# Relation rows of a graph kernel's scores: from ScalarE's SBUF copy to a PSUM operand of VectorE

## The edit

VectorE's relation add reads the relation rows in PSUM, where TensorE left them, and ScalarE's copy with its two SBUF buffers and its semaphore is gone. The relation rows and the turned sort pieces, which shared two double-buffered banks, get one bank each. TensorE picks the queries first and then the relation rows, which wait for the add of the step before. ScalarE's one-hots wait for the relation matmuls of three steps back instead of VectorE's multiply.

```diff
--- before.py
+++ after.py
@@ -32,7 +32,7 @@
 KV_RING = 5
 PICKS = 2
 HOTS = 3
-REL_LAG = 1
+FLIP_LAG = 1
 PIECES = 8
 PIECE = 256
 ID_RING = 2
@@ -656,18 +656,16 @@
         apart = sb("apart", [P, IDS, P], u8)
         hot = [sb(f"hot{u}", [P, IDS, P]) for u in range(HOTS)]
         rel_in = hot[HOTS - 1][:, 0, :].rearrange("p (two d) -> p two d", two=2)
-        rel = [sb(f"rel{u}", [P, U, DH]) for u in range(2)]
         ps_q = [pb(f"ps_q{u}", [P, U, D]) for u in range(PICKS)]
         ps_ids = pb("ps_ids", [P, 2 * 512])
-        ps_small = [pb(f"ps_small{u}", [P, 2, U * DH]) for u in range(2)]
-        ps_rel = [half[:, 0, :].rearrange("p (k d) -> p k d", d=DH) for half in ps_small]
-        ps_flip = [half[:, 1, :] for half in ps_small]
+        ps_rel = pb("ps_rel", [P, 2 * U, DH])[:, 0:U, :]
+        ps_flip = pb("ps_flip", [P, 2, PIECE])[:, 0, :]
         weights_in, rel_ready, rel_zeroed = sem("rel_in_sem"), sem("rel_ready"), sem("rel_zeroed")
         rows_in, rows_used = [nc.alloc_semaphore(name=f"s_rows_in{u}") for u in range(KV_RING)], sem("s_rows_used")
         minus_ready, apart_ready, hot_ready = (sem(f"s_{n}") for n in ("minus_ready", "apart_ready", "hot_ready"))
         v_stored, ids_in = [sem(f"s_v_stored{u}") for u in range(KV_RING)], [sem(f"s_ids_in{u}") for u in range(ID_RING)]
         picked, picked_used, scored = sem("s_picked"), sem("s_picked_used"), sem("s_scored")
-        rel_picked, rel_copied = sem("s_rel_picked"), sem("s_rel_copied")
+        rel_picked = sem("s_rel_picked")
         ids_spread, half_step = sem("s_ids_spread"), sem("s_half_step")
         keys, two_signs, ident = t["keys"], t["two_signs"], t["ident"]
         pair = [keys[0][:, :].bitcast(fp32), keys[1][:, :].bitcast(fp32)]
@@ -728,7 +726,7 @@
             act.wait_ge(weights_in, 2 * 16)
             nc.scalar.mul(rel_02[:, :, :], rel_in[:, :, :], 0.2).then_inc(rel_ready, 1)
             act.wait_ge(minus_ready, 1)
-            for g in range(G + REL_LAG):
+            for g in range(G + FLIP_LAG):
                 if g < G:
                     act.wait_ge(ids_spread, g + 1)
                     if g + ID_RING < G:
@@ -738,20 +736,16 @@
                     nc.scalar.activation(apart[:, :, :].rearrange("p n e -> p (n e)"), ps_ids[:, 0:IDS * P], ACT.Abs, bias=minus_p[:, 0:1]).then_inc(apart_ready, 1)
                     act.wait_ge(apart_ready, g + 1)
                     if g >= HOTS:
-                        act.wait_ge(picked_used, g - HOTS + 1)
+                        act.wait_ge(rel_picked, g - HOTS + 1)
                     nc.scalar.activation(hot[g % HOTS][:, :, :], apart[:, :, :], ACT.Relu,
                                          scale=-1.0, bias=t["ones"][:, 0:1]).then_inc(hot_ready, 1)
-                r = g - REL_LAG
+                r = g - FLIP_LAG
                 if r >= 0:
                     for f, (at, _) in enumerate(MERGES):
                         n = r - at - 3
                         if 0 <= n < PIECES:
                             act.wait_ge(flipped, PIECES * f + n + 1)
-                            nc.scalar.copy(pair[0][:, n * PIECE:(n + 1) * PIECE], ps_flip[r % 2]).then_inc(flip_copied, 1)
-                    act.wait_ge(rel_picked, r + 1)
-                    if r >= 2:
-                        act.wait_ge(rows_used, r - 1)
-                    nc.scalar.copy(rel[r % 2][:, :, :], ps_rel[r % 2]).then_inc(rel_copied, 1)
+                            nc.scalar.copy(pair[0][:, n * PIECE:(n + 1) * PIECE], ps_flip).then_inc(flip_copied, 1)
 
         @block.vector
         def _(dve):
@@ -816,9 +810,9 @@
             for g in range(G):
                 key = rows[g % KV_RING][:, :, :].rearrange("p (pair two) (half d) -> p pair (two half) d", two=2, half=2)[:, :, 0:4:3, :]
                 by_head = key.rearrange("p pair two (h d) -> p pair two h d", h=H)
-                dve.wait_ge(rel_copied, g + 1)
+                dve.wait_ge(rel_picked, g + 1)
                 dve.wait_ge(rows_in[g % KV_RING], 16 * U * (g // KV_RING + 1))
-                dve.tensor_tensor(by_head, by_head, rel[g % 2][:, :, :].rearrange("p (pair two) d -> p pair two d", two=2)
+                dve.tensor_tensor(by_head, by_head, ps_rel.rearrange("p (pair two) d -> p pair two d", two=2)
                                   .unsqueeze(3).broadcast_to([P, U // 2, 2, H, DH]), ALU.add)\
                     .then_inc(rows_used, 1)
                 dve.wait_ge(rows_used, g + 1)
@@ -849,28 +843,26 @@
                 pe.wait_ge(hot_ready, g + 1)
                 if g + 1 < G:
                     spread_ids(g + 1)
-                if g >= 2:
-                    pe.wait_ge(rel_copied, g - 1)
-                for f, (at, _) in enumerate(MERGES):
-                    n = g - 2 - at - 3
-                    if 0 <= n < PIECES:
-                        pe.wait_ge(flip_copied, PIECES * f + n + 1)
-                for j in range(PAIRS):
-                    last = nc.tensor.matmul(ps_rel[g % 2][:, 2 * j:2 * j + 2, :], hot[g % HOTS][:, U + j, :], rel_02[:, :, :],
-                                            start=True, stop=True)
-                last.then_inc(rel_picked, 1)
                 if g >= PICKS:
                     pe.wait_ge(picked_used, g - PICKS + 1)
                 for k in range(U):
                     last = nc.tensor.matmul(ps_q[g % PICKS][:, k, :], hot[g % HOTS][:, k, :], q[k], start=True, stop=True)
                 last.then_inc(picked, 1)
+                if g:
+                    pe.wait_ge(rows_used, g)
+                for j in range(PAIRS):
+                    last = nc.tensor.matmul(ps_rel[:, 2 * j:2 * j + 2, :], hot[g % HOTS][:, U + j, :], rel_02[:, :, :],
+                                            start=True, stop=True)
+                last.then_inc(rel_picked, 1)
                 for f, (at, source) in enumerate(MERGES):
                     n = g - at - 3
                     if 0 <= n < PIECES:
                         pe.wait_ge(to_flip, 4 * f + n // 2 + 1)
+                        if f or n:
+                            pe.wait_ge(flip_copied, PIECES * f + n)
                         for c in range(PIECE // P):
                             col = n * PIECE + c * P
-                            last = nc.tensor.transpose(ps_flip[g % 2][:, c * P:(c + 1) * P], pair[source][:, col:col + P], ident[:, :])
+                            last = nc.tensor.transpose(ps_flip[:, c * P:(c + 1) * P], pair[source][:, col:col + P], ident[:, :])
                         last.then_inc(flipped, 1)
 
 
```

## The computation

```python
Q = (enh @ Wq + bq).reshape(N, H, D)            # N 12500, H 4, D 64
K = (enh @ Wk + bk).reshape(N, H, D)
V = (enh @ Wv + bv).reshape(N, H, D)
rel = rel_w[edge_relations]                     # 64 relations
mod_k = K[src] + 0.2 * rel[:, None, :]
scores = jnp.einsum('ehd,ehd->eh', Q[dst], mod_k) / D ** 0.5
...                                             # softmax over dst, sum of V, norm; second layer
```

## The kernel as it stood

| what | value |
| --- | --- |
| median of 3 runs | 6220.17 us (6218.26 to 6230.04) |
| the profiled execution, its span | 6219.3 us |
| busy share of the span: PE, DVE, ACT, POOL | 74%, 71%, 42%, 70% |
| HBM traffic, mean over the span | 212 GB/s |
| relation add L821, first and last start | 350.0 us, 2668.6 us |
| merge operations on VectorE, 600 to 2600 us (L806, L804, L783, L786) | 81.1 + 80.9 + 38.9 + 38.1 = 239.0 us |
| mean of one gather in the second layer (L1538) | 955 ns |

### Its profile

One profiled execution on the slowest core, in us unless ns is written; L12 is line 12 of the kernel. 1 busy time (PEld: TensorE's weight loads), 2 busy tenths in 40 slices (PEclk: granted clock), 3 DMA queues, 4 the chain that ended last, 5 costly groups with the idle time before them and its releaser, 6 DMA issues. The chain is left out here.

```text
span 6219.3 us, 71222 instructions
## 1 busy us (share of the span) xinstructions
PE 4618.2 (74%) x15535; PEld 2972.0 (48%) x15535; DVE 4422.7 (71%) x9217; ACT 2622.0 (42%) x6438; POOL 4346.1 (70%) x4010
## 2 busy tenths in 40 slices
PE   9977777777777777738999988986666666666662
PEld 5555545545555555426666664443333333333331
DVE  7958778787877776687888888975555555555557
ACT  2243433434333333328888866752222222222223
POOL 0067777777777777718888865557777777777772
PEclk9977787777777777759999998997777787777776
DMA  7678888888888889817777753345666666666664
GB/s 240 207 236 280 283 283 281 284 278 283 283 279 281 278 288 301 290 46 249 246 247 247 247 179 99 102 116 161 162 163 162 161 162 162 161 161 162 162 162 140
DMA packets 732973, 1323.51 MB, mean 213 GB/s; under 512 B 91415, under 2 KB 403191, under 8 KB 732237
## 3 DMA queue, kind: packets, MB, share of 16 engines
q0 software_dynamic: 208288, 644.62, 36.8%
q1 hardware_dynamic: 453101, 556.96, 26.9%
q10 hardware_dynamic: 71170, 117.38, 6.3%
HBM read 1019.47 MB, written 299.13 MB: 212 GB/s over the span
## 5 line engine op out<-in xcount | busy, mean ns | idle before, releaser
L1538 POOL DMA_INDIRECT t_rows<-xj_rows,other x1564 | 1493.6, 955 | 492.5 <-issue 476.1
L1640 PE MATMUL ps_xsum<-t_rows,t_att 128*128 x3328 | 1254.3, 531 | 720.8 <-DVE t_att L1593 720.4
L865 PE MATMUL ps_q<-node_tab,hot 128*128 x3328 | 1230.8, 535 | 543.3 <-DVE s_rows L826 541.5
L1640 PEld LDWEIGHTS ps_xsum<-t_rows,t_att 128*128 128x128 f32 x3328 | 759.6, 255 | 1216.0 <-issue 919.1
L1593 DVE SCALAR_TENSOR_TENSOR t_att<-iota,local,t_att 128x128 f32<-128x128 f32 x1664 | 576.5, 347 | 949.1 <-ACT t_att L1572 946.3
L865 PEld LDWEIGHTS ps_q<-node_tab,hot 128*128 128x128 f32 x3328 | 856.5, 270 | 769.8 <-DVE s_rows L826 611.0
L716 POOL DMA_INDIRECT s_rows<-vk_rows,other x832 | 976.2, 1173 | 253.6 <-issue 240.5
L1572 ACT ACTIVATE t_att<-t_att,t_rows 128x128 f32<-128x128 f32 x1664 | 531.2, 389 | 1428.5 <-SPq L1525 1413.8
L716 POOL DMA_INDIRECT s_rows<-kv_rows,other x832 | 837.6, 1007 | 253.4 <-issue 223.2
L821 DVE TENSOR_TENSOR s_rows<-s_rows,rel 128x1024 f32<-128x1024 f32 x416 | 510.6, 1227 | 534.3 <-DMA s_rows<-vk_rows,other 530.2
L1188 PE MATMUL ps_sum<-a_terms,a_hot 128*128 128x260 f32 x3328 | 831.0, 393 | 73.8 <-DVE node_tab L1169 47.4
(11 more groups left out here) (232 smaller groups left out, 4343.3 us busy)
## 6 DMA issues: line engine op xcount, KB each, us to landing
v_edges<-s_rows SPq DMA_DIRECT2D x416, 512.0 KB, 4.8
a_terms<-v_edges SPq DMA_DIRECT2D x416, 512.0 KB, 4.8
t_att<-a_rows ACTq DMA_DIRECT2D x416, 256.0 KB, 3.6
t_rows<-xj_rows,other POOLq DMA_INDIRECT x1564, 3.3
kv_rows<-kv_out SPq DMA_DIRECT2D x97, 256.0 KB, 2.1
vk_rows<-kv_out SPq DMA_DIRECT2D x194, 128.0 KB, 2.0
s_rows<-kv_rows,other POOLq DMA_INDIRECT x832, 4.3
s_rows<-vk_rows,other POOLq DMA_INDIRECT x832, 4.5
```

Source lines behind the costliest of these rows:

```text
L865: last = nc.tensor.matmul(ps_q[g % PICKS][:, k, :], hot[g % HOTS][:, k, :], q[k], start=True, stop=True)
L1538: pool.indirect_dma_start(out=rows[:, at:at + XW], out_offset=None, in_=t["xj_rows"], in_offset=bass.IndirectOffsetOnAxis(ap=t["other1"][: ...
L1640: nc.tensor.matmul(ps_sum[g % 4][:, k, :], att[g % ATT_RING][:, k, :], xj[k], start=True, stop=True)\
```

## On the chip

Run time went down by 1.7%.

The changed kernel takes 6115.73 us (median of 4 runs, 6108.30 to 6117.89) against 6224.22 us beside it: a ratio of 0.9826, 95% interval 0.9813 to 0.9838, or 108.5 us less. The profiled execution has a span of 6112.4 us.

The account below looks back on a forecast made before the run. GpSimd's gathers were taken to bound the score stage; of their 224 us excess the relation add had 145 us, cut to a 130 us gain for the DMA queues, giving 6090 us, range 6025 to 6170.

Parts of the forecast that it names:

- The main cause: Score stage: the relation add on two SBUF operands holds GpSimd's gathers; one PSUM operand should free them.
- The floor: Score stage: a gather alone takes about 0.955 us plus 0.30 us of gap, 5.04 us a step of four.
- What the gathers lose above this floor: Score stage: mean gather 1.09 us against 0.955 us, 4 x 415 times, an excess of 224 us from VectorE.
- The split of the excess: Score stage: by busy time the relation add has 439 of 678 us, or 145 us; merges keep stalling gathers.
- The deduction of 15 us for the DMA queues: Score stage: freer gathers want about 300 GB/s, so a little comes off the add's 145 us, leaving 130 us.
- The way to a slower kernel: Score steps: VectorE awaits the single relation bank, 0.7 us in a third, and the stall stays: about 6315 us; chance 0.06.

## Review

### Why the prediction was right

The main cause is as forecast: VectorE's relation add, once it takes one operand from PSUM, no longer holds up the indirect gathers that GpSimd issues, and these bound the score stage. The gathers' busy time fell from 1813.8 to 1704.7 us, 109.1 us, and the kernel by 108.5 us. With ScalarE's copy put back, so that the add reads two SBUF operands again and all else stays changed, the kernel took 6222.8 us, the time before. With a copy kept that nobody reads it took 6113.3 us, and with TensorE's old order and the old wait of the one-hots 6109.1 us: the operand is the gain, and the copy and the order are only what it takes to have it. The banks of their own were in all these runs; without the PSUM operand they gave nothing. The Trainium skill says the same in "SBUF — State Buffer", section "Who interferes with whom": a VectorE instruction with two SBUF inputs contends with a GpSimd instruction that reads SBUF, and one with at most one does not (outside modes that this add does not use). These traces agree: before, all 237 gathers that began well inside an add were held, by 0.59 us on average; after, none of 256.

The floor was right. The forecast took 0.955 us for a gather alone, from the second layer, and 5.04 us a step. With the sort's merges moved out of the way the stage ran gathers of 0.956 us and steps of 5.05 us ((2447.5 - 353.1) / 415). What the gathers lose above this floor was forecast at 224 us and measured at 222.6 us.

The split of the excess was mis-sized, and with it the gain: 130 us were forecast and 108.5 us measured. The excess was shared between the add and the merges by busy time, 145 us to 79 us. In the kernel before, the add in fact had 189 us of it and the merges 33 us; with the merges moved behind the stage in the kernel before, the add alone cost 197.5 us. But the merges did not stay at 33 us: without the add they cost 113 us. So 189 us went and 80 us came back. That the forecast came within 22 us is in part luck: the add's share was taken 44 us too small, the return of 80 us was not foreseen, and the two errors partly cancel.

A sharing by busy time treats the stalls as independent, and they are not. A gather that the add held ends 0.82 us after it, and the next starts 0.30 us later, 1.12 us after the add's end; VectorE's next operation ends 1.26 us after it. The gather's start thus falls 0.14 us before that end, and the following ones keep this place, as both engines go on in steps of about 1.26 us. A gather that starts so late in an operation is hardly held (one that began 0.12 us before the end took 0.96 us). The trace shows this place: in the kernel before, all 720 gathers that began during the multiply or the reduction began in its last 0.2 us, and 130 began within 0.06 us of the end of one of the 184 full-length merges; after, it was 93 of 698, and 8. So fewer than 10 gathers began well inside a full-length merge before, and over 100 after. The add's stall had kept the merges from doing harm, and its removal gave them that back. The run with the copy put back shows this in the other direction: the add cost 186 us again, the merges only 30 us, and all 718 gathers that began during the multiply or the reduction began in its last 0.2 us. That the add's stall shields the gathers is thus shown by undoing the change; that their place is the way in which it does so is read from these counts, and was not varied by itself.

The deduction of 15 us for the DMA queues had no ground, though it brought the forecast nearer: with the merges moved out and the add on PSUM the stage ran at 313 GB/s, and GpSimd waited for no more than the 0.30 us that lie between any two gathers.

The way to a slower kernel, VectorE waiting for the single relation bank, did not come about. In the waits of VectorE after the change, 335 to 2600 us (total us, times, longest), it is

```profile
DVE s_rows L815 <- DMA s_rows<-vk_rows,other: 413.3, 274, 5.0
DVE s_rows L815 <- PE ps_rel L854: 23.0, 3, 21.4
```

23.0 us in three waits, of which one makes up 21.4 us; in the steps VectorE still waits for gathered rows.

The kernel is faster clear of noise, as was held likeliest at 0.86, but by 1.7%: for whoever counts a change only from 2% on it is the same, which had 0.08.

### What to carry to other kernels

When gathers on GpSimd bound a stage, compare the mean time of one with a clean stretch, and look in the timeline at which VectorE operation's end the long ones hang; if it is one with two SBUF operands and TensorE makes one of them, leave that one in PSUM. Do not share an excess among several stalls by busy time: when two engines go in nearly equal steps, one stall can shift the phase and hide another, and then the removal of the first is worth less than its own share. What the stage would be without any of them (here 5.05 us a step) is the bound that counts for the next change: 113 us are still in the merges.

### What the runs showed that was not expected

Stalls were far from additive: the add cost the gathers 197.5 us without the merges beside it, the merges 113.5 us without the add's stall, and both together 222.6 us.

The single bank for turned sort pieces seems to have a price that the score stage hides. With the merges moved behind the score steps, the stretch from the first turned piece to the start of the last merge operation took 366.8 us in the changed kernel, which has a single bank for pieces (2451.7 to 2818.5 us), and 300.7 us in the kernel before, which has two (2647.5 to 2948.2 us). The difference of 66 us accounts for why these two kernels (6382.1 and 6510.7 us) are 129 us apart, though their gathers differ by 197.5 us. That the single bank makes it was not isolated.
